# A fused embedding, linear attention and expert kernel: a second embedding buffer, later low weights, two load queues, one add moved

## What was changed

Four things are changed. `emb` has two buffers, used in turn: ScalarE writes a group's embeddings without waiting for the norm of the group before, and those of group 1 in one go. GpSimd makes the second and third block of the last low weights only after the third norm of group 2 (`s_x3` at 12). Of the first round's four row loads, two stay on SyncE's queue and two are issued by ScalarE. And at the end the routed add of group 1's first half runs ahead of the last gated block of the shared expert, and no longer behind it.

```diff
@@ -124,7 +124,7 @@
         cwr = sa("cwr", [UROWS, D], F32R)
         gam = sa("gam", [P, D])
         bet = sa("bet", [P, D])
-        emb = sa("emb", [P, GT, D])
+        emb = sa("emb", [P, 2, GT, D])
 
         xn = sa("xn", [P, GT, D])
         xt = sa("xt", [P, 3, GN], F32R)
@@ -424,7 +424,9 @@
             for k in range(2):
                 for half in range(2):
                     sp.wait_ge(s_scat[k][half], 16 * HALF)
-            load(0, 0)
+
+            sp.dma_start(xs[:, ROW_AT[0]:ROW_AT[0] + ROW], sorted_x[0:P, :]).then_inc(s_xl[0], 16)
+            sp.dma_start(xs[:, ROW_AT[1]:ROW_AT[1] + 2 + P], sorted_x[P:2 * P, 0:2 + P]).then_inc(s_xl[1], 16)
             load(1, 1)
             sp.wait_ge(s_kept, 1)
             load(2, 0)
@@ -504,6 +506,9 @@
                 if not more:
                     rsqrt(2, g - 1)
                     for j in range(LANES):
+                        if j == 1:
+
+                            pool.wait_ge(s_x3, GT * g)
                         low_chunk(g, j)
 
             pool.memset(vp[:, :, :, HD:HD + 1], 1.0).then_inc(s_const, 1)
@@ -566,14 +571,14 @@
             act.wait_ge(s_const, 1)
             act.activation(rstd3[:, 0:1], zero[:, 0:1], ACT.Exp)
 
-            def embed(g, tiles=range(GT)):
-                if g:
-
-                    act.wait_ge(s_h0, GT * (g - 1) + tiles[-1] + 1)
-                for t in tiles:
+            def embed(g):
+                if g >= 2:
+
+                    act.wait_ge(s_h0, GT * (g - 2) + GT)
+                for t in range(GT):
                     if t % 2 == 0:
                         act.wait_ge(s_conv, 2 * g + t // 2 + 1)
-                    act.activation(emb[:, t, :], conv_bank(g, t)[:, (t % 2) * D:(t % 2 + 1) * D], ACT.Copy,
+                    act.activation(emb[:, g % 2, t, :], conv_bank(g, t)[:, (t % 2) * D:(t % 2 + 1) * D], ACT.Copy,
                                    scale=msk[:, g * GT + t:g * GT + t + 1]).then_inc(s_emb, 1)
 
             def high_first(b):
@@ -667,11 +672,10 @@
 
             act.wait_ge(s_aw[0], 16)
             act.activation(wqk[:, 0::2, :], raw_qk[:, :, :], ACT.Copy).then_inc(s_whi, 1)
-            embed(1, (0, 1))
+            embed(1)
             act.wait_ge(s_aw[1], 16)
             act.activation(wvg[:, 0::2, :], raw_vg[:, :, :], ACT.Copy).then_inc(s_whi, 1)
             high_first(0)
-            embed(1, (2, 3))
             high_first(1)
             act.wait_ge(s_const, 3)
             attention(0)
@@ -738,6 +742,12 @@
             high_down(DOWN_CHUNKS - 1)
             shared(1, 4, HTILES)
             shared(2, 0, HTILES)
+
+            for k in range(2):
+                for half in range(2):
+                    act.wait_ge(s_scat[k][half], 16 * HALF)
+            act.dma_start(xs[:, ROW_AT[1] - D + P:ROW_AT[1]], sorted_x[P:2 * P, 2 + P:ROW]).then_inc(s_xl[1], 16)
+            act.dma_start(xs[:, ROW_AT[2]:ROW_AT[2] + ROW], sorted_x[2 * P:3 * P, :]).then_inc(s_xl[2], 16)
 
             def high_rows(i, odd):
                 act.wait_ge(s_xT, i + 1)
@@ -866,13 +876,13 @@
             def scaled_by_gamma(g, tiles=range(GT)):
                 dve.wait_ge(s_rs[0], g + 2 if g else tiles[0] // 2 + 1)
                 for t in tiles:
-                    dve.scalar_tensor_tensor(out=emb[:, t, :], in0=emb[:, t, :], scalar=mv[:, 0, t, 0:1],
+                    dve.scalar_tensor_tensor(out=emb[:, g % 2, t, :], in0=emb[:, g % 2, t, :], scalar=mv[:, 0, t, 0:1],
                                              in1=gam[:, :], op0=ALU.subtract, op1=ALU.mult).then_inc(s_gam, 1)
 
             def embedding_norm(g, tiles=range(GT)):
                 for t in tiles:
                     dve.wait_ge(s_gam, GT * g + t + 1)
-                    dve.scalar_tensor_tensor(out=tile_of(h, g, t)[:, 0, :], in0=emb[:, t, :],
+                    dve.scalar_tensor_tensor(out=tile_of(h, g, t)[:, 0, :], in0=emb[:, g % 2, t, :],
                                              scalar=rstd[:, 0, t:t + 1],
                                              in1=bet[:, :], op0=ALU.mult, op1=ALU.add).then_inc(s_h0, 1)
 
@@ -1028,7 +1038,7 @@
                 if g >= 2:
                     statistics3(g - 2)
                 if g + 2 < GROUPS:
-                    statistics(0, g + 2, lambda t: emb[:, t, :], 1e-12, s_emb)
+                    statistics(0, g + 2, lambda t: emb[:, g % 2, t, :], 1e-12, s_emb)
                 if g < GROUPS - 1:
                     normed(g + 1)
                 else:
@@ -1061,7 +1071,7 @@
             onehot_first(1)
             first, second = (0, 1), (2, 3)
             for b, tiles in enumerate((first, second)):
-                gathered(0, 0, lambda t: emb[:, t, :], s_emb, tiles)
+                gathered(0, 0, lambda t: emb[:, 0, t, :], s_emb, tiles)
                 variance_first(0, b, 1e-12)
             dve.wait_ge(s_conv, 2)
             next_onehot(1)
@@ -1081,7 +1091,7 @@
             weights_low(0)
             weights_low(1)
             low_first(1)
-            gathered(0, 1, lambda t: emb[:, t, :], s_emb)
+            gathered(0, 1, lambda t: emb[:, 1, t, :], s_emb)
             variance(0, 1, 1e-12)
             for g in range(GROUPS - 1):
                 attention(g)
@@ -1288,11 +1298,13 @@
                 dve.tensor_tensor(h[:, tiles, :], back[k][:, tiles, :], h[:, tiles, :], ALU.add).then_inc(s_sum, 1)
 
             for m in range(HTILES):
+                if m == HTILES - 1:
+                    add_routed(1, 0)
                 shared_hidden(3, m)
                 if m == 0:
                     results(ROUNDS - 1, 0)
-                if m >= HTILES - 3:
-                    add_routed((m - HTILES + 3) // 2, (m - HTILES + 3) % 2)
+                if m in (HTILES - 3, HTILES - 2):
+                    add_routed(0, m - HTILES + 3)
             for n in range(3, 2 * GROUPS):
                 add_routed(n // 2, n % 2)
             dve.wait_ge(s_sum, 2 * GROUPS)
```

## What the kernel has to compute

```python
h = concat([conv(onehot, W3), conv(onehot, W5), conv(onehot, W7)]) * mask
h = layernorm(h, eps=1e-12) * gamma + beta
x = layernorm(h)                                   # attention
q, k, v = elu(x @ Wq) + 1, elu(x @ Wk) + 1, x @ Wv
out = causal_sum(q, k, v) / max(causal_sum(q, k, 1), 1e-6)
h = h + (out @ Wo) * sigmoid(x @ Wg)
x = layernorm(h)                                   # experts
gates, idx = top_k(softmax(x @ router_w), 2); gates = gates / sum(gates)
routed = sum over the two experts e of gate * ((silu(x @ w_gate[e]) * (x @ w_up[e])) @ w_down[e])
shared = (silu(x @ ws_gate) * (x @ ws_up)) @ ws_down
alpha = sigmoid(x @ sg_w + sg_b)
h = h + alpha * shared + (1 - alpha) * routed
```

## Baseline

| what | value |
|---|---|
| time, median of 3 runs | 278.73 us (278.35 to 279.13) |
| the profiled execution | 278.59 us, its span 276.9 us |
| TensorE (PE) busy | 257.4 us, 93% |
| VectorE (DVE) busy | 192.0 us, 69% |
| ScalarE (ACT) busy | 146.7 us, 53% |
| GpSimd (POOL) busy | 124.8 us, 45% |
| chain that ended last | PE 70%, DVE 13%, issue 5%, POOL 4%, ACT 3%, DMA 3% |
| granted TensorE clock | 1.00 |

### Its profile

The page is one execution under the profiler, slowest core; times in us unless marked ns, Lnnn a source line. Parts: engine busy times, 40 slices in busy tenths (PEclk is TensorE's granted clock), DMA queues, the critical chain, the costliest instruction groups (busy, mean ns, idle before and its releaser), DMA issues.

```text
span 276.9 us, 5239 instructions
## 1 busy us (share of the span) xinstructions
PE 257.4 (93%) x1595; PEld 233.7 (84%) x1595; DVE 192.0 (69%) x560; ACT 146.7 (53%) x385; POOL 124.8 (45%) x142
## 2 busy tenths in 40 slices
PE   1687899999999997899999999989999999999995
PEld 1586788998898896667998998889999999998894
DVE  2999898587448689968127423157899899886286
ACT  4446959828828744543403102145887887875210
POOL 2541774445345383201776577200466465556300
PEclk9999999999999999999999999999999999999999
DMA  5509995006006007000224022231343443312397
GB/s 126 203 3 271 269 244 150 0 7 168 0 2 170 0 4 255 2 2 0 83 78 129 29 79 82 77 96 45 104 124 107 119 127 100 102 58 73 104 353 268
DMA packets 22876, 29.15 MB, mean 105 GB/s; under 512 B 5010, under 2 KB 17579, under 8 KB 22852
## 3 DMA queue, kind: packets, MB, share of 16 engines
q1 hardware_dynamic: 19190, 21.76, 28.5%
q0 software_dynamic: 3408, 7.02, 7.3%
q10 hardware_dynamic: 254, 0.08, 0.2%
HBM read 16.38 MB, written 12.46 MB: 104 GB/s over the span
## 4 chain that ended last, share of the span: by engine, by line
PE 70%; DVE 13%; issue 5%; POOL 4%; ACT 3%; DMA 3%; SPq 0%; ACTq 0%; DVEq 0%; POOLq 0%
PE bank L1523 13%; PE bank L1672 13%; PE bank L1437 5%; PE bank L1367 5%; PE bank L1444 4%; PE bank L1540 4%; POOL sorted_x L543 4%; PE bank L1351 4%; PE bank L1454 3%; PE bank L1694 3%; PE bank L1692 2%; PE bank L1365 2%; DVE h L1288 2%; PE bank L1664 2%; PE bank L1679 2%
## 5 line engine op out<-in xcount | busy, mean ns | idle before, releaser
L552 POOL DMA_INDIRECT routed<-ys,dest x39 | 37.9, 972 | 45.4 <-DVE ys L1254 37.5
L1523 PE MATMUL bank<-x3t,wgu 128*128 128x512 f32 x240 | 57.0, 393 | 0.0
L1523 PEld LDWEIGHTS bank<-x3t,wgu 128*128 128x128 f32 x240 | 44.6, 188 | 9.0
L543 POOL DMA_INDIRECT sorted_x<-x,pos x32 | 32.4, 1012 | 28.4 <-issue 24.4
L697 ACT ACTIVATE sg<-bank 128x512 f32<-128x512 f32 x24 | 14.3, 598 | 49.7 <-PE bank L1523 49.7
L985 DVE TENSOR_TENSOR hid<-bank,sg 128x512 f32<-128x512 f32 x24 | 16.5, 690 | 30.7 <-ACT sg L697 21.9
L1540 PE MATMUL bank<-wsdn,hid 128*128 128x192 f32 x192 | 32.3, 326 | 0.0
L1540 PEld LDWEIGHTS bank<-wsdn,hid 128*128 128x128 f32 x192 | 31.5, 190 | 0.4
L486 POOL TENSOR_TENSOR wgu<-stage,wgu 128x768 fp32r<-128x768 f32 x12 | 22.0, 1860 | 9.6 <-DVE xt L890 9.6
L1672 PE MATMUL bank<-wgu,xst_even 128*128 x105 | 21.7, 348 | 0.1
L479 POOL TENSOR_SCALAR_AFFINE_SELECT sT<-sT 128x256 f32<-128x256 f32 x32 | 13.2, 437 | 14.7 <-ACT sT L634 14.7
(11 more groups left out here) (202 smaller groups left out, 560.9 us busy)
## 6 DMA issues: line engine op xcount, KB each, us to landing
stage<-w_gu_dram SPq DMA_DIRECT2D x12, 384.0 KB, 4.1
sorted_x<-empty SPq DMA_DIRECT2D x6, 582.0 KB, 11.8
wgu<-routed SPq DMA_DIRECT2D x8, 384.0 KB, 5.9
xs<-sorted_x SPq DMA_DIRECT2D x26, 97.0 KB, 2.0
stage<-w_dn_dram SPq DMA_DIRECT2D x4, 384.0 KB, 4.8
out_dram<-h SPq DMA_DIRECT2D x3, 384.0 KB, 4.3
xs<-sorted_x SPq DMA_DIRECT2D x13, 65.0 KB, 1.9
routed<-ys,dest POOLq DMA_INDIRECT x39, 2.3
```

The source lines that it names most:

```text
L543: pool.indirect_dma_start(out=sorted_x, out_offset=bass.IndirectOffsetOnAxis(ap=pos[:, k, t:t + 1].bitcast(U32), axis=0), in_=x3[:, t, :], ...
L552: pool.indirect_dma_start(out=routed, out_offset=bass.IndirectOffsetOnAxis(ap=dest[:, odd, KEPT[j]:KEPT[j] + 1].bitcast(U32), axis=0), in_ ...
L1523: mm = pe.matmul((shared_bank, up_bank)[k](g, m)[:, :], w, x, start=n == 0, stop=n == 4)
```

## Measured

Run time went down by 0.85%.

| | before | after |
|---|---|---|
| time, median | 279.12 us (278.35 to 279.58, 6 runs) | 277.08 us (276.20 to 277.68, 6 runs) |
| the profiled execution | 278.59 us, span 276.9 | 277.52 us, span 275.8 |
| ratio after / before | | 0.9915, 95% interval 0.9887 to 0.9943 |

What follows compares the result with a forecast made beforehand. Four stretches with different limits were costed separately, with TensorE running nearly without a gap between them, so gains pass on: 0.6 + 2.3 + 0.7 + 0.3 = 3.9 us, 278.7 - 3.9 = 274.8 us, range 273.8 to 276.1.

Steps and rivals of the forecast that it cites:

- The hold, forecast at 2.3 us: Last low weights: VectorE's four norms no longer run beside GpSimd's blocks; 2.6 us go there, 2.3 us counted.
- the strongest way to the other side: Held blocks move contention onto VectorE's following work, delay last rsqrts; ScalarE's longer copies delay first projections: 279.5 us; slower 0.02.
- The second buffer, forecast at 0.6 us: Start: ScalarE's 2.60 us idle goes, scores end nearly 2 us sooner, but GpSimd's masks leave about 0.6 us.
- The prediction's other fear: Start: ScalarE's longer early copies delay the first projections; with the held blocks' contention, all gains are eaten, 279.5 us.
- The row loads on two queues, forecast at 0.7 us: First sorted rows: two queues shorten TensorE's 0.81 us wait for the last of four loads; 0.7 us counted.
- The add moved ahead, forecast at 0.3 us: End: the earlier routed add fills VectorE's 0.36 us wait; gains 0.3 us if its rows have landed.

## Review

### Where the prediction went wrong, and where it held

The main cause of the measured 2.0 us is the hold of the second and third low-weight block. Without it the four norms on VectorE run beside GpSimd's three blocks and take 3.90 us; with it, 1.25 us, and the stretch from group 3's value projections to the shared expert's unbroken matmuls shrinks from 33.57 to 31.43 us. With the hold alone taken out, the kernel went back to 278.63 us, 0.9987 of the kernel before, where the whole change gives 0.9915. The other three parts together cannot be told from zero there (interval 0.9964 to 1.0010).

**The hold, forecast at 2.3 us: right, and a little too high.** It measured 2.14 us. The first block was over before the norms began, and the two others ended 1.69 us before GpSimd's next rsqrt was wanted, so they did not hold up the last rsqrts, which the prediction had named as the strongest way to the other side. The 2.3 was VectorE's 2.6 less something because TensorE's last projection moves less. TensorE did move less, by 1.9 us, once its wait of 1.72 us for VectorE was gone. But VectorE's chain set what was left, and it lost in two other places. After its norms it now lost about 0.2 us until TensorE's last weighted sums were done. And its two residual adds beside the held blocks took 0.92 us, where they took 0.62 without them; that is 0.3 us of the contention given back. The Trainium skill's page "SBUF — State Buffer", section "SBUF: two separate sides", says that VectorE and GpSimd share a port pair that one of them holds for a whole instruction. The trace agrees in kind: 0.31 us a norm alone, 0.98 us beside the blocks.

**The second buffer, forecast at 0.6 us: the step that failed.** The prediction took the start of GpSimd's masks as the only bound that is left once ScalarE no longer waits, and let the 0.6 us run on through unbroken TensorE work. It overlooked that VectorE bounds the same stretch further on. Released early, the score copies let GpSimd make its eight masks in one run of 3.73 us, where the kernel before had two runs of four. They then lie beside VectorE's second pass of the embedding norm. Eight kernels were profiled, before, after and six variants. That pass takes 1.98 us in all five with two buffers and 1.39 or 1.40 in the three with one. With TensorE's start made fast by seven matmuls of zeros, its weighted sums came 0.60 us early (30.82 against 31.42), just as forecast. But VectorE came to the division after them only 0.12 us early (34.23 against 34.35), TensorE waited for the result halfway through group 1's projections, and 0.09 us was left at group 1's values (43.60 against 43.69). Where both started slow, in one pair of executions with three matmuls of zeros in each kernel, two buffers brought the values 1.08 us earlier (44.72 against 45.80), so what the buffer gives hangs on the start. With the buffer taken back and the other three parts kept, the kernel took 276.63 us (0.9905 of before, with the buffer 0.9915): no gain, if anything a loss too small to measure here. The Trainium skill's page "SBUF — State Buffer", section "SBUF: two separate sides", says that a VectorE operation with two SBUF inputs blocks against a GpSimd operation that reads SBUF. The 0.58 us agree with that. That the masks cause it is read from the eight traces, not tried by itself.

The prediction's other fear, that ScalarE's longer early copies delay the first projections, did not come true. With one buffer TensorE waited 1.13 us ahead of them, behind ScalarE's copies; with two and a fast start, 0.34.

The buffer goes with something else that the prediction did not have. A mean granted clock of 0.995 or less stands in 12 of the 33 executions with two buffers (three of the changed kernel's six) and in 2 of the 45 with one that were run for comparison. In each of the four kernels with two buffers that have such executions, their median lies 0.6 to 1.1 us above the median of the others, though there are only two to four of them in each. One was profiled, in the kernel with the routed add put back: the grant was at the lower level of 1.2 GHz from about 32.9 to 36.3 us, after TensorE's wait for the masks, and group 1's values started at 44.28 us after a fast start, where 43.60 came without such a fall. Where the grant fell in the others isn't known, and that the buffer brings it about isn't tried by itself.

**The row loads on two queues, forecast at 0.7 us: held in the profile, not in every execution.** The wait of 0.81 us for the first sorted rows fell away, and the stretch to them from the shared expert's product for group 1 shrank by 0.69 us. But in three of the five other profiled kernels with the two queues TensorE waited again, 0.35, 0.50 and 0.77 us. The stretch was 25.55 to 26.25 us long in the five, against 26.28 and 26.46 in the two with one queue. The mean difference is 0.6 us. The part was not taken back by itself.

**The add moved ahead, forecast at 0.3 us: this step failed too.** The prediction took VectorE's wait ahead of the last gated block as what sets the end, and made one condition, that this add's own rows have landed. They had landed in the profile after, and the wait of 0.36 us was filled. But the last loads set the end: VectorE waited 0.54 us for them, and the stretch from the last shared product's start to VectorE's first addition of its result grew from 7.35 to 7.85 us. A wait for a routed load among the last six adds stands in five of the eight profiled executions, with either order; in one of them it is the add moved ahead itself that waited, 0.48 us. In the two kernels with the new order and no such wait the stretch was 6.69 and 6.90 us, a gain of 0.45 to 0.66. With the order of before put back the kernel took 276.85 us (0.9899), the same time within the intervals.

**What was not in the sum: the start's speed.** The prediction took the start of the kernel before for that of the kernel after. Four projections took TensorE 0.74 us there. In the profile after it took 1.20 us for the same work, until about 19 us, and that accounts for the 1.28 us lost at the start: group 1's values started at 44.97 us, and at 43.60 with a fast start. The change alone does not cause it: up to 13 us TensorE's work was the same, the kernel before with three matmuls of zeros showed it too, at 2.1 us (group 1's values at 45.80 instead of 43.69), and the changed kernel with the add put back started fast. The Trainium skill's page "TensorE: Matmul & The Clock Gate", section "What's actually happening", says that the number of slow matmuls at a kernel's start varies from run to run; these traces agree, with the fast state from about 13, 15 or 18 to 19 us.

Together: 2.14 and about 0.6 from the two parts that held, nothing that could be measured from the two others, 2.7 us. The measured 2.0 us has an interval of 1.6 to 3.2 us (0.57 to 1.13% of 279.12). How much of the last 0.7 us is scatter of the runs, how much the start's speed, whose share in the unprofiled runs isn't known, and how much the lower grants stays open.

### What to carry to other kernels

When two engines slow each other, moving one's work past the other's critical operations can be worth most of the difference of durations: here one wait on a semaphore gave 2.1 of 2.65 us, nearly all of the gain. Before a wait's removal is credited, follow not only the next bound but each engine that must also arrive before the stream runs unbroken, and ask what the released work will now run beside. Measure a gain of half a microsecond against several executions, since a start state or a late load can move a single profile by more than that.

### What the runs showed of the hardware

- TensorE's matmuls took 1.6 times as long (1.20 against 0.74 us for the same four) in a stretch where the record of the granted clock says 1.00. The record is not enough at a kernel's start; the durations of equal matmuls have to be compared. Three more matmuls of zeros between 5.7 and 7.9 us did not prevent it in the two executions profiled; with four further ones from about 1 us the one execution profiled was fast at 14 us. Without any, two of the five executions profiled were fast at 13 us.
- A grant at the lower level of 1.2 GHz is shown as such elsewhere. In the kernel with the add put back, TensorE had waited 1.17 us for a mask, up to 30.57, and was fully busy from there until the grant fell at about 32.9 us; four matmuls of 65 columns that take 0.61 us took 1.07. Group 1's values, which start at 43.60 us after a fast start without such a fall, started at 44.28. These are its windows, with the same columns as above:

```profile
32.00:33.00 1.00, 1.00 (x11) 1.00 (x10) 1.00 (x3) 0.14 (x1) 1.00 (x3) 0.92 1.13 246
33.00:34.00 1.00, 1.00 (x7) 1.00 (x7) 1.00 (x4) 0.00 (x0) 0.84 (x2) 0.50 1.16 241
```

and in its timeline:

```profile
32.85 1.07 PE L1377 MATMUL bank<-vp,sT 128*128 128x65 f32 x4
...
44.28 4.30 PE L1454 MATMUL bank<-wvg,xt 128*128 128x448 f32 x20
```
